# A DLRM tower on one core: the last table lookup in two steps, gram steps and layer records alternating on TensorE, relus on ScalarE

**Trace summary.** The page is one execution under the profiler, slowest core; times in us unless marked ns, Lnnn a source line. Parts: engine busy times, 40 slices in busy tenths (PEclk is TensorE's granted clock), DMA queues, the critical chain, the costliest instruction groups (busy, mean ns, idle before and its releaser), DMA issues.

```text
span 120.0 us, 3513 instructions
## 1 busy us (share of the span) xinstructions
PE 104.5 (87%) x1558; PEld 72.2 (60%) x1558; DVE 66.8 (56%) x126; ACT 34.4 (29%) x51; POOL 66.0 (55%) x75
## 2 busy tenths in 40 slices
PE   4968999999999999999698759999999996416993
PEld 4933545454545545454287649988987975415990
DVE  4089999999999999950034604911354223070022
ACT  4111566270707172433310312401241241001200
POOL 2777776777767777677777677776740000000000
PEclk9999999999999999999999999999999999995589
DMA  1799999999797999212122222221220000000000
GB/s 53 244 260 297 260 260 261 257 261 230 193 238 199 274 250 252 75 44 59 51 49 71 49 57 57 49 66 49 62 53 0 5 0 0 5 0 5 3 0 1
DMA packets 5736, 13.80 MB, mean 115 GB/s; under 512 B 1845, under 2 KB 1845, under 8 KB 5721
## 3 DMA queue, kind: packets, MB, share of 16 engines
q1 hardware_dynamic: 3544, 9.11, 28.8%
q0 software_dynamic: 2176, 4.46, 15.1%
HBM read 13.57 MB, written 0.00 MB: 113 GB/s over the span
## 4 chain that ended last, share of the span: by engine, by line
PE 75%; DVE 12%; issue 6%; DMA 4%; ACT 1%; SPq 0%; DVEq 0%
PE gram L253 13%; PE gram L257 13%; PE layer_ps L287 12%; PE gram L249 12%; PE gram L271 11%; PE layer_ps L318 6%; PE turned L238 5%; DVE grams L500 5%; DMA ids_wide<-small_ids 4%; DVE onehot L515 2%; PE layer_ps L281 2%; PE layer_ps L327 2%; DVE cols L402 2%; DVE rest L525 1%; DVE h L486 1%
## 5 line engine op out<-in xcount | busy, mean ns | idle before, releaser
L219 POOL DMA_INDIRECT rows<-table,ids_sb x68 | 65.2, 959 | 21.8 <-issue 20.4
L515 DVE TENSOR_SCALAR onehot<-ids,row_number 125x512 bf16<-125x512 f16 x72 | 23.3, 392 | 4.1 <-ACT ids L438 4.1
L271 PE MATMUL gram<-cols 128*32 128x28 f32 x1024 | 13.4, 196 | 6.8 <-issue 4.8
L249 PE MATMUL gram<-onehot,table 125*128 125x512 bf16 x72 | 17.0, 379 | 1.0 <-DMA table<-table 1.0
L402 ACT COPY cols<-turned 128x512 f32<-128x512 f32 (+1 forms) x14 | 13.1, 950 | 15.0 <-PE turned L238 15.0
L253 PE MATMUL gram<-onehot,rest 125*128 125x512 bf16 x72 | 17.0, 379 | 0.3 <-DVE rest L525 0.3
L257 PE MATMUL gram<-onehot,low 125*128 125x512 bf16 x72 | 17.0, 379 | 0.0
L271 PEld LDWEIGHTS gram<-cols 128*32 128x32 f32 x1024 | 11.2, 109 | 9.7 <-issue 7.9
L443 ACT COPY cols<-gram 128x512 f32<-128x512 f32 x9 | 9.6, 1064 | 24.2 <-PE gram L257 24.2
L287 PE MATMUL layer_ps<-pairs,w1p 126*128 126x128 f32 x96 | 14.6, 316 | 0.9 <-ACT pairs L432 0.9
L402 DVE COPY cols<-turned 128x512 f32<-128x512 f32 (+1 forms) x6 | 5.6, 939 | 16.9 <-PE turned L238 16.9
(11 more groups left out here) (33 smaller groups left out, 55.2 us busy)
## 6 DMA issues: line engine op xcount, KB each, us to landing
table<-table SPq DMA_DIRECT2D x9, 448.0 KB
ids_wide<-small_ids SPq DMA_DIRECT2D x9, 256.0 KB, 7.0
rows<-table,ids_sb POOLq DMA_INDIRECT x68, 6.1
w1p<-w_pairs SPq DMA_DIRECT2D x1, 756.0 KB
w1d<-w_dense SPq DMA_DIRECT2D x1, 512.0 KB, 7.1
w2s<-w SPq DMA_DIRECT2D x1, 512.0 KB, 11.5
table<-table SPq DMA_DIRECT2D x9, 52.0 KB
dense_sb<-dense SPq DMA_DIRECT2D x1, 256.0 KB, 7.7
```

The lines of the kernel that those rows point to most:

```text
L219: pool.indirect_dma_start(rows[:, t, n, :], None, tables[n], bass.IndirectOffsetOnAxis(ap=ids_sb[:, t, f - 1:f].bitcast(U32), axis=0)).the ...
L249: pe.matmul(found_ps[j % 2], table_halves[:, j % TABLES, 2 * c * D + 1:2 * (c + 1) * D:2], onehot[:, j % HOTS, c, :], start=(c == 0), stop ...
L271: last = pe.matmul(gram_rows[Q * k:Q * (k + 1), q, 0:G], one, one[:, 0:G], start=True, stop=True)
L515: dve.tensor_scalar(onehot[:, j % HOTS, c, :], ids16[0:VP, j % 2, :], row_number[:, c:c + 1], None, ALU.is_equal).then_inc(onehot_ready, 1)
```

**Timings so far.**

- median of three runs: 122.92 us
- profiled execution, its own time: 121.84 us
- its span in the trace: 120.0 us
- TensorE matmul busy: 104.5 us (87%), 1558 records
- TensorE weight loads busy: 72.2 us (60%)
- VectorE busy: 66.8 us (56%)
- ScalarE busy: 34.4 us (29%)
- GpSimd busy: 66.0 us (55%), its last gather is issued at 87.65 us
- granted TensorE clock, mean: 0.972; 0.83 from 99.5 us to the end, 1.00 from 50 to 99.5 us
- share of the chain that ended last: TensorE 75%, VectorE 12%, issue 6%, DMA 4%

**Task.**

```python
# 512 samples, 26 tables of 1,000 to 125,000 rows x 128, dense 512 x 128; all float32
e = jnp.stack([tbl_f[ids[:, f]] for f in range(26)], axis=1)            # 512 x 26 x 128
combined = concatenate([dense[:, None, :], e], axis=1)                  # 512 x 27 x 128
gram = einsum('bfd,bgd->bfg', combined, combined)                       # 27 x 27 per sample
z = concatenate([dense, gram[:, iu, ju]], axis=1)                       # upper triangle: 128 + 351
h = concatenate([z, dense], axis=1)                                     # 607
h = maximum(h @ W_top1 + b_top1, 0.0)                                   # 512
h = maximum(h @ W_top2 + b_top2, 0.0)                                   # 256
y = h @ W_top3                                                          # 1
```

**Patch.** The last of the nine lookups is done in two steps. The first tile's 128 columns are looked up alone, into a quarter of a bank of `layer_ps`, and are copied alone; the other three tiles' 384 columns follow into another bank of `layer_ps`, and 22 of these 24 matmuls stand one by one between the 32 steps of the first tile's gram. In the grams of tiles 1 and 2, the 12 matmuls of layer 1 over the pairs stand one by one between the steps from 13 on, in place of two blocks of six; the dense part of layer 1 of tile 1 goes between the steps of gram 2, and that of the last tile from before the last transposes into the last gram. Some transposes move: group (1, 3) to between the two lookup steps, (1, 4) and (2, 0) behind the first gram, (2, 1) into the second. The relus of tiles 0 to 2 are all done by ScalarE; VectorE keeps only its half of the last tile's. VectorE's copies and gram turns stand in another order.

```diff
@@ -121,6 +122,8 @@
         layer_ps = ps("layer_ps", [P, 4, BANK])
 
         found_ps = [gram[:, j, :] for j in range(2)]
+        found_first_ps = layer_ps[:, 2, 0:P]
+        found_others_ps = layer_ps[:, 3, 0:(TILES - 1) * P]
         h1_ps = [layer_ps[:, n // 2, n % 2 * P:(n % 2 + 1) * P] for n in range(C1)]
         h2_ps = [layer_ps[:, 2, 0:P], layer_ps[:, 3, CHUNKS * P:(CHUNKS + 1) * P]]
         pairs_ps = layer_ps[0:PAIRS, 3, 0:CHUNKS * P]
@@ -238,38 +241,69 @@
                     last = pe.transpose(turned[:, b, n, :], rows[:, t, f - RESIDENT - 1, :], identity[:])
                 last.then_inc(group_turned[b], 1)
 
+            def part_of(j, part, c):
+
+                b = j % TABLES
+                upper = slice(2 * c * D + 1, 2 * (c + 1) * D, 2)
+                return (table_halves[:, b, upper], rest_halves[:, b, upper], low[:, b, c * D:(c + 1) * D])[part]
+
+            def wait_for_part(j, part):
+
+                if part == 0:
+                    pe.wait_ge(table_landed[j], 32)
+                elif part == 1:
+                    pe.wait_ge(rest_ready, j + 1)
+                else:
+                    pe.wait_ge(low_ready, j + 1)
+
             def look_up(j):
 
 
                 if j >= 2:
                     pe.wait_ge(found_copied, j - 1)
-                pe.wait_ge(table_landed[j], 32)
-                for c in range(VC):
-                    pe.wait_ge(onehot_ready, VC * j + c + 1)
-                    pe.matmul(found_ps[j % 2], table_halves[:, j % TABLES, 2 * c * D + 1:2 * (c + 1) * D:2],
-                              onehot[:, j % HOTS, c, :], start=(c == 0), stop=False)
-                pe.wait_ge(rest_ready, j + 1)
-                for c in range(VC):
-                    pe.matmul(found_ps[j % 2], rest_halves[:, j % TABLES, 2 * c * D + 1:2 * (c + 1) * D:2],
-                              onehot[:, j % HOTS, c, :], start=False, stop=False)
-                pe.wait_ge(low_ready, j + 1)
-                for c in range(VC):
-                    last = pe.matmul(found_ps[j % 2], low[:, j % TABLES, c * D:(c + 1) * D],
-                                     onehot[:, j % HOTS, c, :], start=False, stop=(c == VC - 1))
+                for part in range(PARTS):
+                    wait_for_part(j, part)
+                    for c in range(VC):
+                        if part == 0:
+                            pe.wait_ge(onehot_ready, VC * j + c + 1)
+                        last = pe.matmul(found_ps[j % 2], part_of(j, part, c), onehot[:, j % HOTS, c, :],
+                                         start=(part == 0 and c == 0), stop=(part == PARTS - 1 and c == VC - 1))
                 last.then_inc(found, 1)
 
-            def gram_part(t, qs):
-
-                if qs.start == 0:
-                    if t > 0:
-                        pe.wait_ge(gram_turned, t)
-                    for b in range(BANKS):
-                        pe.wait_ge(group_copied[b], uses(t, NG, b))
-                for q in qs:
-                    for k in range(QUADS):
-                        one = cols[:, t, Q * k + q, :]
-                        last = pe.matmul(gram_rows[Q * k:Q * (k + 1), q, 0:G], one, one[:, 0:G], start=True, stop=True)
-                if qs.stop == Q:
+            def look_up_first_tile(j):
+
+
+                for part in range(PARTS):
+                    wait_for_part(j, part)
+                    for c in range(VC):
+                        if part == 0:
+                            pe.wait_ge(onehot_ready, VC * j + c + 1)
+                        last = pe.matmul(found_first_ps, part_of(j, part, c), onehot[:, j % HOTS, c, 0:P],
+                                         start=(part == 0 and c == 0), stop=(part == PARTS - 1 and c == VC - 1))
+                last.then_inc(found, 1)
+
+            def look_up_other_tiles(j, steps):
+
+                for i in steps:
+                    part, c = i // VC, i % VC
+                    last = pe.matmul(found_others_ps, part_of(j, part, c), onehot[:, j % HOTS, c, P:TILES * P],
+                                     start=(i == 0), stop=(i == PARTS * VC - 1))
+                    if i == PARTS * VC - 1:
+                        last.then_inc(found, 1)
+
+            def wait_for_tile(t):
+
+                if t > 0:
+                    pe.wait_ge(gram_turned, t)
+                for b in range(BANKS):
+                    pe.wait_ge(group_copied[b], uses(t, NG, b))
+
+            def gram_step(t, q):
+
+                for k in range(QUADS):
+                    one = cols[:, t, Q * k + q, :]
+                    last = pe.matmul(gram_rows[Q * k:Q * (k + 1), q, 0:G], one, one[:, 0:G], start=True, stop=True)
+                if q == Q - 1:
                     last.then_inc(gram_done, 1)
 
             def turn_pairs(t):
@@ -287,24 +321,30 @@
                 return pe.matmul(h1_ps[n], weights[:, n * P:(n + 1) * P], rhs,
                                  start=start and n % 2 == 0, stop=stop, skip_group_check=True)
 
-            def layer1_dense(t):
+            def layer1_dense(t, ns):
 
 
                 pe.wait_ge(w1d_summed, 1)
-                if t > 0:
-                    pe.wait_ge(h1_relued[0], t)
-                    pe.wait_ge(h1_relued[1], t)
-                for n in range(C1):
+                for n in ns:
+                    if t > 0 and n % 2 == 0:
+                        pe.wait_ge(h1_relued[n // 2], t)
                     layer1(n, w1ds, dense_t[:, t, :], start=True)
 
-            def layer1_pairs(t, ns):
-                pe.wait_ge(w1p_landed, 16)
-                pe.wait_ge(pairs_copied, t + 1)
-                for n in ns:
-                    for c in range(CHUNKS):
-                        last = layer1(n, w1p[:, c, :], pairs[:, t % 2, c, :], stop=(c == CHUNKS - 1))
-                    if n % 2 == 1:
+            def layer1_pairs(t, steps):
+
+                for i in steps:
+                    n, c = i // CHUNKS, i % CHUNKS
+                    if i == 0:
+                        pe.wait_ge(w1p_landed, 16)
+                        pe.wait_ge(pairs_copied, t + 1)
+                    last = layer1(n, w1p[:, c, :], pairs[:, t % 2, c, :], stop=(c == CHUNKS - 1))
+                    if n % 2 == 1 and c == CHUNKS - 1:
                         last.then_inc(h1_done[n // 2], 1)
+
+            def beside_gram(i, q, count, first):
+
+                span = Q - first
+                return range(i + count * max(q - first, 0) // span, i + count * max(q + 1 - first, 0) // span)
 
             def layer2(t, ns):
 
@@ -335,61 +375,72 @@
                     transpose_dense()
                 for t, k in beside_lookup(j):
                     transposes(t, k)
-                look_up(j)
-
-
-            pe.wait_ge(cols_zeroed, 1)
+                if j < RESIDENT - 1:
+                    look_up(j)
+
+
+            steps = PARTS * VC
+            look_up_first_tile(RESIDENT - 1)
+            transposes(1, 3)
+            look_up_other_tiles(RESIDENT - 1, range(2))
             pe.wait_ge(found_copied, RESIDENT)
-            first, second = range(0, C1 // 2), range(C1 // 2, C1)
-            gram_part(0, range(0, 8))
-            transposes(1, 3)
-            gram_part(0, range(8, 16))
+            wait_for_tile(0)
+            for q in range(Q):
+                gram_step(0, q)
+                look_up_other_tiles(RESIDENT - 1, beside_gram(2, q, steps - 2, 0))
+
+
             transposes(1, 4)
-            gram_part(0, range(16, 24))
             transposes(2, 0)
-            gram_part(0, range(24, Q))
-
-
-            layer1_dense(0)
-            transposes(2, 1)
-            gram_part(1, range(0, 16))
-            turn_pairs(0)
-            gram_part(1, range(16, 24))
-            transposes(2, 2)
-            layer1_pairs(0, first)
-            gram_part(1, range(24, Q))
-            layer1_pairs(0, second)
+            layer1_dense(0, range(C1))
+            pe.wait_ge(found_copied, RESIDENT + 1)
+            wait_for_tile(1)
+            for q in range(Q):
+                gram_step(1, q)
+                if q == 2:
+                    transposes(2, 1)
+                if q == 7:
+                    turn_pairs(0)
+                if q == 9:
+                    transposes(2, 2)
+                layer1_pairs(0, beside_gram(0, q, C1 * CHUNKS, 13))
 
 
             transposes(2, 3)
             transposes(2, 4)
             layer2(0, range(C1))
-            layer1_dense(1)
-            gram_part(2, range(0, 16))
-            layer3(0)
-            turn_pairs(1)
-            gram_part(2, range(16, 24))
-            layer1_pairs(1, first)
-            gram_part(2, range(24, Q))
-            layer1_pairs(1, second)
+            pe.wait_ge(cols_zeroed, 1)
+            wait_for_tile(2)
+            for q in range(Q):
+                gram_step(2, q)
+                if q % 2 == 0 and q < 2 * C1:
+                    layer1_dense(1, range(q // 2, q // 2 + 1))
+                if q == 7:
+                    layer3(0)
```

(94 more changed lines are left out.)

**Forecast.** TensorE was taken to set the time. Filled gaps and waits of 4.5 us, plus about 2 us faster gram issue, less some 0.7 for cut lookups and about 2 for switches, net about 3.9 us: 119.0 us, 116.2 to 122.6.

**After the run.** The edit cost 3.5% of the run time.

The changed kernel takes 127.0 us, the median of four runs (126.21 to 127.61), against 122.81 us for four runs of the kernel before. The ratio is 1.0347, with a 95% interval of 1.0265 to 1.0429: slower by about 4.2 us. Some executions of a kernel fall into a second, slower state (124.51 us of the kernel before is one), and every ratio here compares executions outside it, so it is not the quotient of the medians.

The account below looks back on a forecast made before the run.

Parts of the forecast that it names:

- about 2 us, an estimate, for 54 switches between quarter-array and full-array records: Between gram steps on TensorE: a cost of about 2 us in all for 54 changes between quarter-array and full-array records.
- the strongest way to the other side: If the full array drains before a gram step, 54 switches at 0.15 us take 8 us: about 125 us; slower 0.10.
- The gap ahead of the first gram (1.15 us): TensorE between last lookup and first gram record: 1.15 us filled, the first tile's quarter being copied during the remaining lookup.
- The standstills of the gram (1.18 and 1.93 us): Gram stops without a releaser, 1.18 us in the second tile, 1.93 in the last: mostly filled by work moved there.
- The gain from faster gram issue ("about 2 us"): Over three grams: about 2 us won if half the distance between 14.8 and 9.3 ns per gram record goes.
- The lookup cut in two ("some 0.7 us"): Last lookup on TensorE: cutting 24 lookups in two costs some 0.7 us.
- The relus (0.27 us): Ahead of layer 2: the relu's wait of 0.27 us goes.
- The tail's clock: At the kernel's end: the low clock of the tail stays.

**Why the prediction was wrong.**

Forecast were 119.0 us, 116.2 to 122.6, and faster; measured were 127.0 us, slower by a ratio of 1.0347.

**The step that failed: "about 2 us, an estimate, for 54 switches between quarter-array and full-array records".** It is the main cause of the measured outcome. A gram step works on quarters of the array (32 weight columns), a lookup or a layer matmul on all 128 columns, and going from one shape to the other and back, a round trip, cost far more than the 0.04 us that the term allows for each. The trace of the changed kernel has 0.235 us for a round trip between a bf16 lookup and a gram step and 0.315 us between a float32 layer 1 matmul and a gram step. Of the 54 full-array matmuls that the change puts between gram steps, 51 have gram steps on both sides: 21 x 0.235 + 30 x 0.315 = 14.4 us, some seven times the term. Three runs bear it out. With the same matmuls alternating two at a time, so 27 round trips fewer, the kernel took 119.83 us, 7.2 us less (7.6 by those prices). With these matmuls in blocks and all else of the change kept it took 119.98 us, and was then faster than the kernel before, by a ratio of 0.9785. With the lookups issued as four matmuls in the gram's own 32-column shape the round trip's price vanished while records came (0.22 us in place of 0.46 for a lookup and a step), though the kernel stayed at 127.85 us: TensorE stood still for 2.4 us in the first gram, and the end of the kernel took 2.3 us longer.

The prediction gave no row for its 2 us. The timeline of TensorE in the kernel before has one, for one of the two ways:

```profile
52.78 0.60 PE L238 MATMUL turned<-identity,rows 128*128 128x128 f32 x4
53.22 1.89 PE L249 MATMUL gram<-onehot,table 125*128 125x512 bf16 x8
...
60.60 0.66 PE L238 MATMUL turned<-identity,rows 128*128 128x128 f32 x4
61.18 0.77 PE L271 MATMUL gram<-cols 128*32 128x28 f32 x64
```

Four transposes start 0.44 us before a full-array lookup and 0.58 us before a gram step. That is 0.14 us for the way to the gram's shape alone, or some 7 us for 51 of them (an estimate from these rows), without the way back. The prediction had named this mechanism as the strongest way to the other side, at 0.15 us a switch and 125 us, and gave slower a chance of 0.10.

What exactly TensorE does in the gap is not settled. Behind a full-array lookup the weight loads of a gram step start together with its first matmul (both at 56.45 us in the changed kernel), so none is taken ahead; behind a lookup in the gram's shape they start 0.16 us before it (55.67 and 55.83 us). Whether the array must first be empty or the load is only late was not told apart. The Trainium skill (TensorEngine Tiling (Array Packing), Key Properties) says that changing the tiling mode, and not just the tile, drains the engine. The traces agree that a change of shape costs time, 0.235 and 0.315 us for a round trip; that a drain is what takes it no run here shows.

**The gap ahead of the first gram (1.15 us): right.** It is filled in the changed kernel.

**The standstills of the gram (1.18 and 1.93 us): right in kind.** They were to be filled by other work. With single full-array matmuls between the steps 0.17 and 0.42 us are left; with them in blocks there were 1.44 us in the first gram, 0.52 and 0.97 in the second and 1.10 in the last. That instructions come too slowly is supported, not isolated by a run of its own: in the last gram of the kernel before, the only transfer is one of 0.02 MB on the instruction queue at 102.88 us, and TensorE goes on at 105.26; in the changed kernel it is at 108.55, and it goes on at 111.12; with the lookups in four parts at 105.26, and it goes on at 108.00. The nine other standstills of 0.4 us and more in the grams of the kernel before and of those with pairs, blocks and lookups in four parts also end 2.2 to 2.8 us after such a transfer begins, though gathers run beside it ahead of the last gram. The Trainium skill (Runtime: NRT & Kernel Launch, Instruction fetch mechanics) says that a sequencer fetches its instructions in blocks of 16 KiB and that the cost of crossing from one block to the next is mostly hidden. The transfers have that size (12 of them moved 0.20 MB in the kernel before); if they are such fetches, the cost is not hidden behind gram records of 8 to 14 ns.

**The gain from faster gram issue ("about 2 us"): larger.** Gram records (two to a matmul) cost 8 ns each between full-array ones (eight more take 0.06 to 0.07 us), against a mean of 13.1 ns (13.4 us for 1024) before. At most that is 5 us over four grams, an estimate from those two figures. With the gaps filled (1.15 us ahead of the first gram, 0.54, 1.01 and 1.51 of the standstills in the first, second and last gram, 0.27 for the relu, together 4.5) that is some 9.5 us at most. The round trips' 14.4 us exceed the 4.2 us lost by 10.2 us, and the 5.8 us by which the two traces differ by 8.6; the sum closes to about a microsecond and was not taken apart further.

**The lookup cut in two ("some 0.7 us"): too large.** Twenty-four lookups of 128 columns took 1.34 us and one of 384 columns 0.163 us, together 0.219 us a pair; whole ones of 512 columns stood 0.216 us apart. The cut costs under 0.1 us.

**The relus (0.27 us): right.** No wait for a relu stands ahead of layer 2 of tiles 0 and 1 any more.

**The tail's clock: as forecast.** It was granted 0.83 from the last transposes to the end before and 0.84 after.

**What to carry to other kernels.**

Matmuls of 32 weight columns and of 128 should be kept in runs. Before interleaving them, price the way there and back, and multiply by the round trips. A place where single ones alternate gives the price (here 0.235 to 0.315 us); where there is none yet, compare how soon the other shape and the same shape follow the same work (here 0.58 and 0.44 us). Filler between small matmuls did fill the standstills, but it has to win more than its round trips cost: one at a time the kernel lost 4.2 us, and two at a time, with a single standstill marked, of 0.64 us in the last gram, it took 119.83 us, no less than the 119.98 us with the filler in blocks. Putting the filler into the small shape removed the price of the round trip but brought more instructions and, in the first gram, standstills of 0.91 and 1.48 us that neither the singles nor the pairs had there.

**What the runs showed of the hardware that was not expected.**

A change of weights, of type (bf16 to float32) or of bank cost nothing that shows here between full-array records (0.44 to 0.45 us ahead of either kind), nor between quarter-array ones; only the change of shape did. With one shape, TensorE took a lookup in four parts and eight gram records in 0.22 us, which is what they take apart (0.163 + 0.065 us). The low clock also came at another point of the end: with the lookups in four parts the last gram stood still for 1.88 us from 106 us on, and the granted clock was 0.50 (1.2 GHz) from 110 to 118 us, with a part of that gram in it; in the changed kernel, with 0.42 us of standstill, it was still 1.00 (2.4 GHz) from 110 to 112 us. That the standstill moved it is not shown: in the kernel before, the last gram stood still for 1.93 us until 105.26 us, and the clock was still 1.00 from 106 to 108 us.
